# First GAT pass: order of the segment-maximum work, the staging copies and the small transposes

### What does this kernel compute?

```python
e = jax.nn.leaky_relu(a_src[src] + a_dst[dst], 0.2)      # [E, H], H = 4
m = jax.ops.segment_max(e, dst, num_segments=n)          # largest score of each node
e = jnp.exp(e - m[dst])
denom = jax.ops.segment_sum(e, dst, num_segments=n)
alpha = e / denom[dst]
msg = x[src] * alpha[..., None]                          # [E, H, C]
out = jax.ops.segment_sum(msg, dst, num_segments=n)
```

### What was edited?

Maxima of tiles and of both tile ends are found first (`run` with a second scan, `whole1`), before anything is known of other tiles. Both ends go to TensorE together (`ends_out`), are resolved along the row of tiles (`link`), come back together (`ends_back`), and two scans in `top` finish. A window thus has four transposing places (`turn`, `ends_out`, `ends_back`, `tops_back`) where it had six. They stand within the products of steps 2 to 5, behind the second or third of the four tiles, where they stood between steps. On VectorE `run` comes behind the build and the scaling of step 3, and `factor` ahead of the last addition of the window before. On ScalarE the flags of the next window are staged behind the scaling of step 0, with the wait for its gathered rows, and the eight copies of scores stand one by one between the scalings of steps 1 and 2, where all nine copies stood ahead of step 2.

```diff
@@ -1870,37 +1872,31 @@
                 def run(w, step):
                     after(dve, window_turned, w + 1)
                     step(v.tensor_copy(cut1, cut_ps1))
-                    v.tensor_tensor_scan(run1, cut1, own_ps1, -BIG, ALU.add, ALU.max).then_inc(window_run.sem, 1)
-
-                def chain(w, step, tile):
+                    step(v.tensor_tensor_scan(run1, cut1, own_ps1, -BIG, ALU.add, ALU.max))
+                    v.tensor_tensor_scan(backwards(whole1[:, 0:P - 1]), backwards(cut_ps1[:, 1:P]), backwards(run1[:, 0:P - 1]),
+                                         run1[:, P - 1:P], ALU.add, ALU.max).then_inc(window_run.sem, 1)
+
+                def link(w, step, tile):
                     back = of_fine(dve, w, QW + 2, 0, QK)
                     v.tensor_copy(here1, tile_row1[:, :, bass.ds(tile, QK)])
                     step(v.tensor_copy(chain1[:, 0, :], link1[:, bass.ds(back, 1), :].rearrange("o t h -> o (t h)")))
                     after(dve, window_lasts, w + 1)
                     for hd in range(H1):
+                        v.tensor_tensor_scan(backwards(ahead1[:, 0:QK, hd]), backwards(here1[:, 1, :]), backwards(firsts_ps1[:, :, hd]),
+                                             -BIG, ALU.add, ALU.max)
+                    for hd in range(H1):
                         ins = v.tensor_tensor_scan(chain1[:, 1:QK + 1, hd], here1[:, 0, :], lasts_ps1[:, :, hd],
                                                    chain1[:, 0, hd:hd + 1], ALU.add, ALU.max)
-                    ins.then_inc(window_chained.sem, 1)
-
-                def rise(w, step):
-                    after(dve, window_carried, w + 1)
-                    step(v.tensor_copy(carry1, carry_ps1))
-                    step(v.tensor_tensor_scan(raised1, cut1, own_ps1, carry1, ALU.add, ALU.max))
-                    v.tensor_tensor_scan(backwards(firsts1[:, 0:P - 1]), backwards(cut_ps1[:, 1:P]), backwards(raised1[:, 0:P - 1]),
-                                         raised1[:, P - 1:P], ALU.add, ALU.max).then_inc(window_raised.sem, 1)
-
-                def link(w, step):
-                    after(dve, window_firsts, w + 1)
-                    for hd in range(H1):
-                        v.tensor_tensor_scan(backwards(link1[:, 0:QK, hd]), backwards(here1[:, 1, :]),
-                                             backwards(lasts_ps1[:, :, hd]), -BIG, ALU.add, ALU.max)
-                    step(v.tensor_copy(link1[:, QK, :], chain1[:, QK, :]))
-                    v.tensor_tensor(tie1[:, 0:QK - 1, :], link1[:, 1:QK, :],
-                                    here1[:, 2, 0:QK - 1].unsqueeze(2).broadcast_to([1, QK - 1, H1]), ALU.add).then_inc(window_linked.sem, 1)
+                    step(ins)
+                    v.tensor_tensor(link1, ahead1, chain1, ALU.max)
+                    step(v.tensor_tensor(tie1[:, 0:QK, :], ahead1[:, 1:QK + 1, :],
+                                         here1[:, 2, :].unsqueeze(2).broadcast_to([1, QK, H1]), ALU.add))
+                    v.tensor_tensor(tie1[:, 0:QK, :], tie1[:, 0:QK, :], chain1[:, 1:QK + 1, :], ALU.max).then_inc(window_linked.sem, 1)

                 def top(w, step):
                     after(dve, window_tied, w + 1)
-                    step(v.tensor_tensor(tops1[:, P - 1:P], raised1[:, P - 1:P], tie_ps1, ALU.max))
+                    step(v.tensor_copy(tops1[:, P - 1:P + 1], ends_ps1))
+                    step(v.tensor_tensor_scan(raised1[:, 0:P - 1], cut1[:, 0:P - 1], whole1[:, 0:P - 1], tops1[:, P:P + 1], ALU.add, ALU.max))
                     v.tensor_tensor_scan(backwards(tops1[:, 0:P - 1]), backwards(cut_ps1[:, 1:P]), backwards(raised1[:, 0:P - 1]),
                                          tops1[:, P - 1:P], ALU.add, ALU.max).then_inc(window_topped.sem, 1)
...
                 def body(w):
                     here, next_here = fine_here(w), fine_here(w + 1)
                     if next_here:
-                        steps = window_step.of(dve, w + 1, 10)
+                        steps = window_step.of(dve, w + 1, 11)
+                        tile = of_fine(dve, w + 1, QW, 0, ET)
                     for q in range(QW):
-                        if next_here and q == 3:
-                            tile = of_fine(dve, w + 1, QW, 0, ET)
-                            run(w + 1, steps)
                         if here:
                             build(w * QW + q, q % 2)
                             weigh(w * QW + q, q % 2)
+                            if q == 0:
+                                factor(w)
                         if next_here:
+                            if q == 3:
+                                run(w + 1, steps)
                             if q == 4:
-                                rise(w + 1, steps)
+                                link(w + 1, steps, tile)
                             if q == 5:
                                 top(w + 1, steps)
                             if q == 6:
@@ -1950,14 +1948,8 @@
                             if q == 0:
                                 if not (isinstance(w, int) and w == 0):
                                     add(w - 1, QW - 1)
-                                factor(w)
                             else:
                                 add(w, q - 1)
-                        if next_here:
-                            if q == 3:
-                                chain(w + 1, steps, tile)
-                            if q == 4:
-                                link(w + 1, steps)
...
-                def add_up(w, q):
+                def add_up(w, q, meanwhile=None, at=0):
                     s, b = w * QW + q, q % 2
...
                                          start=(t == 0), stop=(t == QT - 1))
                         ins = nc.tensor.matmul(pc[:, b * CE:b * CE + 2 * D], one, flow1[b][:, t * YW + HALF:(t + 1) * YW],
                                                start=(t == 0), stop=(t == QT - 1))
+                        if meanwhile and t == at:
+                            meanwhile(w + 1)
                     ins.then_inc(block_summed.sem, 1)
...
-                def lasts(w):
+                def ends_out(w):
                     after_apart(pe, window_run, w + 1)
+                    nc.tensor.transpose(lasts_ps1.rearrange("o t h -> o (t h)"), run1[:, P - 1:P], ident[:, :])
+                    nc.tensor.transpose(firsts_ps1.rearrange("o t h -> o (t h)"), whole1[:, 0:1], ident[:, :]).then_inc(window_lasts.sem, 1)
+
+                def ends_back(w):
                     after_apart(pe, window_linked, w + 1)
-                    nc.tensor.transpose(tie_ps1, tie1[:, 0:QK, :].rearrange("o t h -> o (t h)"), ident[0:1, 0:1]).then_inc(window_tied.sem, 1)
+                    nc.tensor.transpose(ends_ps1[:, 0:1], tie1[:, 0:QK, :].rearrange("o t h -> o (t h)"), ident[0:1, 0:1])
+                    nc.tensor.transpose(ends_ps1[:, 1:2], link1[:, 0:QK, :].rearrange("o t h -> o (t h)"), ident[0:1, 0:1]
+                                        ).then_inc(window_tied.sem, 1)

...
                 def body(w):
                     here, next_here = fine_here(w), fine_here(w + 1)
+                    amid = {2: (turn, 1), 3: (ends_out, 1), 4: (ends_back, 2), 5: (tops_back, 1)} if next_here else {}
                     for q in range(QW):
-                        if next_here and q == 3:
-                            turn(w + 1)
-                            lasts(w + 1)
-                        if next_here and q == 4:
-                            carries(w + 1)
-                            firsts_up(w + 1)
-                        if next_here and q == 5:
-                            ties(w + 1)
-                        if next_here and q == 6:
-                            tops_back(w + 1)
                         if here:
                             if q == 0:
                                 rescale(w)
-                            add_up(w, q)
+                            add_up(w, q, *amid.get(q, ()))
+                        elif q in amid:
+                            amid[q][0](w + 1)
...
-                def stage_window(w):
-                    need = of_fine(act, w, QW + 1, 1, QN)
+                def stage_flags(w):
                     tile = of_fine(act, w, QW, 0, ET)
                     after(act, window_scored, w)
                     nc.scalar.copy(seen1[:, QH:2 * QH].rearrange("p (t h) -> p t h", h=H1),
                                    cut_tiles1[:, bass.ds(tile, QK)].unsqueeze(2).broadcast_to([P, QK, H1]))
+                    need = of_fine(act, w, QW + 1, 1, QN)
                     wait_apart(act, group_landed.sem, group_landed.past(need))
-                    for k in range(QW):
-                        start = of_fine(act, w, k, 0, (QR - 1) * QT * TW)
-                        ins = nc.scalar.copy(seen1[:, k * QT * H1:(k + 1) * QT * H1].rearrange("p (t h) -> p t h", h=H1),
```

(46 more changed lines are left out.)

### What does the profiler show before the change?

One profiled execution on the slowest core, in us unless ns is written; L12 is line 12 of the kernel. 1 busy time (PEld: TensorE's weight loads), 2 busy tenths in 40 slices (PEclk: granted clock), 3 DMA queues, 4 the chain that ended last, 5 costly groups with the idle time before them and its releaser, 6 DMA issues. The chain is left out here.

```text
span 6411.5 us, 101358 instructions
## 1 busy us (share of the span) xinstructions
PE 3480.2 (54%) x16378; PEld 2938.9 (46%) x16379; DVE 2933.9 (46%) x7516; ACT 2034.7 (32%) x7274; POOL 3910.4 (61%) x4083
## 2 busy tenths in 40 slices
PE   0645555455556357777777748534455555333332
PEld 0544555444555346656665646423444443333331
DVE  4333344344556556666666654533444453222221
ACT  0111111111222135555555533135566652111110
POOL 1777776777777576655554100477777704777776
PEclk9767778766677568999899979666667777555555
DMA  3222222211111223222222120122222204444443
GB/s 102 60 62 63 63 65 63 70 53 53 53 52 53 45 74 93 87 88 87 83 84 79 58 92 0 30 53 53 54 53 54 53 23 135 131 131 131 131 132 110
DMA packets 401376, 474.12 MB, mean 74 GB/s; under 512 B 95282, under 2 KB 295150, under 8 KB 401167
## 3 DMA queue, kind: packets, MB, share of 16 engines
q0 software_dynamic: 130464, 264.37, 15.5%
q1 hardware_dynamic: 144287, 146.87, 7.3%
q10 hardware_dynamic: 126528, 61.89, 3.2%
HBM read 315.65 MB, written 157.15 MB: 74 GB/s over the span
## 5 line engine op out<-in xcount | busy, mean ns | idle before, releaser
L1396 PE MATMUL pa<-arena,weighted 128*128 x4480 | 865.3, 368 | 826.9 <-POOLq L1189 489.6
L1396 PEld LDWEIGHTS pa<-arena,weighted 128*128 128x128 f32 x4480 | 799.3, 274 | 882.1 <-issue 881.8
L1677 POOL DMA_INDIRECT arena<-t_tab,src_idx x784 | 789.6, 1007 | 552.0 <-issue 206.1
L596 POOL DMA_INDIRECT arena<-y_tab,slot x784 | 739.7, 943 | 456.9 <-ACT slot L688 247.6
L1195 POOL DMA_INDIRECT arena<-h_tab,src_idx x784 | 740.2, 944 | 363.7 <-issue 219.7
L1195 POOL DMA_INDIRECT arena<-sage_tab,src_idx x784 | 739.7, 944 | 262.4 <-issue 218.2
L2409 POOL DMA_INDIRECT arena<-t_tab,src_idx x784 | 744.2, 949 | 245.0 <-issue 225.8
L645 DVE TENSOR_TENSOR_SCAN scan_t<-mask,scan_t,pa 128x512 f32<-128x512 bf16 x196 | 250.8, 1280 | 736.6 <-PE pa L669 736.6
L2713 ACT ACTIVATE weighted<-arena,weighted 128x64 f32 x2240 | 552.0, 334 | 19.2
L669 PE MATMUL pa<-ident,arena 128*128 128x128 f32 x784 | 218.3, 434 | 603.7 <-DMA arena<-y_tab,slot 603.7
L2631 PE MATMUL pa<-weighted 128*128 128x130 f32 x2240 | 452.4, 379 | 144.7 <-ACT weighted L2713 130.8
(11 more groups left out here) (526 smaller groups left out, 6722.3 us busy)
## 6 DMA issues: line engine op xcount, KB each, us to landing
gat_tab<-out_rows SPq DMA_DIRECT2D x248, 260.0 KB
scan_rows<-out_rows ACTq DMA_DIRECT2D x196, 256.0 KB, 3.7
arena<-t_tab,src_idx POOLq DMA_INDIRECT x1568
mask<-cut_row SPq DMA_DIRECT2D x196, 128.0 KB, 3.1
arena<-gat_tab SPq DMA_DIRECT2D x7, 1820.0 KB, 7.2
arena<-h_tab,src_idx POOLq DMA_INDIRECT x784
arena<-sage_tab,src_idx POOLq DMA_INDIRECT x784
y_tab<-arena SPq DMA_DIRECT2D x49, 256.0 KB, 2.3
```

Source lines behind the costliest of these rows:

```text
L596: nc.gpsimd.indirect_dma_start(out=rows(c, t), out_offset=None, in_=table[:, :], in_offset=bass.IndirectOffsetOnAxis(ap=slot[:, c, t:t + 1 ...
L1396: ins = nc.tensor.matmul(pa[:, b * CE:b * CE + RW], hot[b][:, t * P:(t + 1) * P], ring[:, bass.ds(start + t * RW, RW)], start=(t == 0), st ...
L1677: nc.gpsimd.indirect_dma_start(out=rows[:, g % QR * QT + t, :], out_offset=None, in_=t1_tab[:, :], in_offset=bass.IndirectOffsetOnAxis(ap= ...
```

### How long did it take before?

| what | value |
|---|---|
| time, median of 3 | 6411.62 us |
| profiled execution, its own time | 6413.51 us |
| its span | 6411.5 us |
| busy over the span: TensorE matmul, VectorE, ScalarE, GpSimd | 54%, 46%, 32%, 61% |
| mean granted TensorE clock over the span | 0.728 of full speed |
| sums of the pass changed here, first to last (`pc` tile) | 2318.1 to 3703 us |

### Did it help?

The edit saved 4.2% of the run time.

The changed kernel takes 6146.32 us (6144.46 to 6146.84) against 6412.47 us beside it: ratio 0.9584 (95% interval 0.9567 to 0.9600), 266 us less. The forecast was 140 us less.

A forecast was written before the change was run, and what follows sets the result against it. TensorE was taken to set the pace, waiting on side work. Net savings of about 6 us a window, 180 us over 30 windows, less 40 us for early gathers, gave 6272 us, range 6215 to 6350 us.

The forecast's parts named there:

- the wait before step 2: Ahead of step 2, TensorE was said to wait 3.9 us for ScalarE, which was staging nine copies.
- the round trip before step 3: Ahead of step 3, TensorE was said to wait behind a transpose, a scan and VectorE's own build.
- the wait of the rescaling: At the next window's rescaling, TensorE was said to wait 1.3 us.
- half-speed sums: In the stretches with the waits at steps 2 and 3, granted clock 0.79 and 0.72 of full speed after idling.
- VectorE's new stalls: Longer `link` and `top` move about 2.5 us of stall to steps 5 to 7; another 2.5 us charged for new stalls.
- step 3's stretch: The 12.0 us around step 3, holding sums of some 4 us at full clock; 5.5 us go after the moved stall.
- the earlier factor: At the next window's rescaling, computing `factor` earlier saves 1.2 us a window.
- the staging: In steps 1 and 2, two stalls of about 2 us replace one of 3.9; 2 us saved, mostly by the clock.
- the early limit: Early in the pass, gathers at 5.05 us a group and ScalarE's row requests two steps earlier take 40 us off.
- The forecast rival: Every window's flags wait 5 us for a group fetch, clock costs 3 us more: 6470 us; chance of slower 0.06.

### Why was the prediction wrong?

**The main cause.** TensorE stands idle for the side work half as long as before, and its sums therefore run nearly always at full clock. Over the pass its idle time fell from 313.6 to 156.0 us and its busy time, for the same 4240 records, from 1072.4 to 960.9 us. Two parts carry most of this and neither alone is it. The spread staging copies, put alone into the kernel before, took 132 us from it; all the rest of the change without them took 168 us (6244.67 against 6413.16 us). These add to 300 us where both together gave 266, so part of what each saves is the same time. With the order of step 3 alone put back (transposes ahead of its sums, scans ahead of its build) the changed kernel lost 94 us. A smaller part stays open: the wait ahead of step 4, 41.2 us over the pass before and gone after, belongs to one of the two hand-overs that the change drops, and fewer hand-overs were not tried alone.

**Right: where the window loses its time.** The prediction named the wait before step 2, the round trip before step 3, the wait of the rescaling, and half-speed sums behind the first two. In one window, late enough in the pass that gathered rows no longer hold it up, steps 0 to 2 fell from 16.57 to 14.60 us, the predicted 2 us, though half of it and not most of it was the clock: the waits fell from 3.91 to 2.92 us (two of 1.46), busy time from 12.66 to 11.68.

**The step that failed: VectorE's new stalls.** The prediction let 2.5 us of VectorE's work move from step 3's stretch into stalls of steps 5 to 7, and charged 2.5 us of new VectorE stalls besides: 5 us a window. They did not come. Step 3's stretch, round trips included, shrank by 8.3 us (12.07 to 3.73), about the 8 that was forecast before this charge, and nothing of it came back: steps 4 to 7 shrank too, from 17.57 to 16.78 us. There TensorE waits 0.53 us at step 5 and 1.07 us at step 7, where it waited 1.27 us at step 7 before. VectorE's work moved to earlier steps, not to later ones. In the kernel before, VectorE stood idle through step 2 until the transposes behind that step's sums were done, and only then ran the scans, the build and the scaling of step 3; in the changed kernel the scans start 1.55 us before step 3's sums (2893.92), behind build and scaling. The first copy of this work, before and then after:

```profile
2880.94 0.29 DVE L1872 COPY scan_t<-pb 128x128 f32<-128x128 f32 x1 [6.11 <-PE pb L2049]
```

```profile
2892.37 0.29 DVE L1874 COPY scan_t<-pb 128x128 f32<-128x128 f32 x1
```

So VectorE was busy 10.23 us in steps 0 to 2 of this window where it had been busy 6.11, 3.38 us in step 3 where it had 7.77, and 15.40 us in steps 4 to 7 where it had 14.77. The prediction did not count the time in which VectorE itself had been waiting. The two waits of before that are gone after, in total, times and longest:

```profile
DVE scan_t L1872 <- PE pb L2049: 193.5, 30, 7.4
...
DVE out_rows L1887 <- PE pb L2057: 63.1, 30, 3.5
```

That is 8.6 us a window of idle VectorE (256.6 / 30). Over the pass its idle time fell from 508 to 228 us, and its busy time hardly changed, 878 to 889 us. With step 3 put back it waited for the first transposes again, 112.3 us over 27 windows. The room is not large: with the transposes only one or two tiles later within their steps, TensorE's waits for VectorE rose by 41 us and the kernel by 23.

Without the 5 us the prediction's terms come to 11.2 us, and the window shows 11.1 (46.2 to 35.1). That they meet so well is partly luck: the earlier factor was worth nothing by itself, and the window of before was a long one (its mean over 30 windows, from the rescaling at 2316.5 us to that at 3672.7, is 45.2 us).

**Mis-sized: the staging.** The prediction expected TensorE to wait twice for about 2 us in steps 1 and 2, in place of once for 3.9. It waits twice for 1.46 us, and the clock counts as much as the waits: with the spread staging alone in the kernel before, idle time and busy time fell by 67 us each. With the nine-copy block put back alone into the changed kernel, TensorE waited 5.18 us in one piece, had half-speed sums behind it, and the kernel lost 98 us, against the 60 us (2 us a window) that the prediction gave this stretch. Steps 0 to 2 then took 18.2 us (2918.65 to 2936.81), more than the 16.57 of the kernel before, where the rescaling's own wait of 1.23 us probably hid some of the block.

**Not there by itself: the earlier factor.** The prediction gave it 1.2 us a window, 36 us in all. With the factor alone put back to its late place, nothing shows (ratio 0.9583 against 0.9584): TensorE's wait for the factor rises from 5.1 to 41.0 us over the pass, and its wait for ScalarE falls from 74.3 to 35.6, as ScalarE gets on with the spread copies meanwhile.

**About right: the early limit.** The prediction took off 40 us for gathers and for ScalarE asking for rows two steps sooner. In the changed kernel ScalarE waits 2.7 to 9.1 us in each of the first ten windows, and under 0.8 us behind them, where the program has it wait for those rows (the profile names no releaser):

```profile
2409.85 0.22 ACT L2102 COPY arena<-weighted 128x32 f32 x1 [9.09 <-issue]
...
2446.71 0.22 ACT L2102 COPY arena<-weighted 128x32 f32 x1 [2.83 <-issue]
...
2669.75 0.22 ACT L2102 COPY arena<-weighted 128x32 f32 x1 [2.70 <-issue]
```

These ten windows take 386.8 us (2317.0 to 2703.76), the twenty behind them 35.0 us each (to 3404.3): 36 us more than ten of those. The forecast rival, this wait in every window and a slower kernel of 6470 us, did not come. How much the rate of GpSimd alone adds was not tried.

**The clock.** In step 3's stretch of one window of the kernel before, with waits of 0.93 and 1.62 us ahead of its sums, the granted clock was 0.72 of full speed; the same stretch after, without idle, shows 1.00. A value between is a mean of two levels, 2.4 and 1.2 GHz: in that kernel the sums of one tile follow those of the last after 0.88 us at the one (2865.01 to 2865.89) and after 1.74 us at the other (2885.58 to 2887.32):

```profile
2865.01 0.61 PE L2039 MATMUL pa<-weighted 128*128 128x264 f32 x2
...
2865.89 0.61 PE L2039 MATMUL pa<-weighted 128*128 128x264 f32 x2
...
2885.58 1.09 PE L2039 MATMUL pa<-arena,weighted 128*128 128x264 f32 x2
...
2887.32 1.09 PE L2039 MATMUL pa<-arena,weighted 128*128 128x264 f32 x2
```

The Trainium skill, page "TensorE: Matmul & The Clock Gate", section "HAM oscillation — how this bites in real kernels", tells of waits between bursts of matmuls that let the clock fall, so that each next burst starts slow. By that rule a wait costs more than its length, and the traces agree: 157.6 us less idle came with 111.5 us less busy time.

### What carries over to other kernels?

Before charging a reordering with stalls on another engine, look at what that engine waits for now. Here a round trip left both ends idle, and the work that moved into VectorE's idle time brought no stall; with the transposes a little later some of the room was gone. Where several waits stand one behind another, undo each alone; some savings (the earlier factor) vanish because the next wait takes their place, and others overlap. Count an idle TensorE at more than its length when sums at half speed follow it.

### What did the runs show of the hardware?

In the changed kernel, after 9.08 us without sums the first sums ran at half speed (1.24 us for the two records of a product, against 0.71), and after 7.72 us likewise; after 2.83 us they ran at full speed at once:

```profile
2414.27 1.24 PE L2031 MATMUL pa<-arena,weighted 128*128 128x264 f32 x2 [9.08 <-ACT arena L2109]
...
2451.13 0.71 PE L2031 MATMUL pa<-arena,weighted 128*128 128x264 f32 x2 [2.83 <-ACT arena L2109]
...
2492.23 1.24 PE L2031 MATMUL pa<-arena,weighted 128*128 128x264 f32 x2 [7.72 <-ACT arena L2109]
```

The length of one idle is not all of it. In the kernel before, after 3.91 us the first product still ran at full speed (0.71 us) and the second at half (1.04 us, where 0.61 is full speed). With step 3 put back, two waits of about 1.5 us with only two small transposes between them were followed by half-speed sums (1.20 us); in the changed kernel two waits of 1.46 us with a whole step's sums between them were not (0.71 us).

Small scans in a row overlapped here: four scans of one row by 32, 243 to 247 ns each, took 0.76 us from the start of the first to the end of the last, not 1.0.
